# A graph network on one core: the third layer's first row of logits placed between the second layer's last units

**Trace summary.** How to read it: one execution, slowest core, us unless ns; L and a number is a source line. 1 busy time by engine, 2 the same in 40 slices (tenths; PEclk the granted TensorE clock), 3 DMA queues, 4 the chain that set the end, 5 groups by cost and what they waited for, 6 DMA issues and landing times.

```text
span 1815.1 us, 16498 instructions
## 1 busy us (share of the span) xinstructions
PE 1660.2 (91%) x5715; PEld 949.6 (52%) x5732; DVE 1308.6 (72%) x1255; ACT 1015.2 (56%) x819; POOL 316.3 (17%) x241
## 2 busy tenths in 40 slices
PE   5979999999895688789888899999999999999998
PEld 3634444444342577778777764444444444444443
DVE  4798887788878999999999802212299999953331
ACT  2598888887999888788887720000144445500000
POOL 1000000000214101212022103000001010157770
PEclk9989999999998699999899999999999999999999
DMA  9788888887563253334344459888700000099994
GB/s 325 238 290 311 279 284 277 278 291 281 173 206 115 93 186 145 145 140 168 138 163 149 149 191 315 273 285 271 252 0 0 12 0 12 12 309 366 359 363 140
DMA packets 158573, 362.10 MB, mean 199 GB/s; under 512 B 8482, under 2 KB 17570, under 8 KB 154290
## 3 DMA queue, kind: packets, MB, share of 16 engines
q1 hardware_dynamic: 112466, 276.86, 44.0%
q10 hardware_dynamic: 40176, 69.74, 11.7%
q0 software_dynamic: 5872, 14.75, 2.4%
HBM read 355.01 MB, written 6.31 MB: 199 GB/s over the span
## 4 chain that ended last, share of the span: by engine, by line
PE 61%; DVE 16%; issue 11%; ACT 10%; DMA 1%; POOL 1%; SPq 0%; DVEq 0%; ACTq 0%; POOLq 0%
PE ps L446 23%; PE ps L420 11%; PE ps L433 10%; DVE work L1205 6%; PE ps L626 4%; ACT adj_ring L805 4%; PE ps L551 3%; PE ps L559 3%; DVE adj_ring L1133 2%; DVE adj_ring L1130 2%; ACT work_small L801 2%; ACT work L815 1%; DVE work L1209 1%; DVE work L1074 1%; ACT work L801 1%
## 5 line engine op out<-in xcount | busy, mean ns | idle before, releaser
L626 PE MATMUL ps<-work 128*128 128x512 f32 x512 | 261.6, 592 | 1.8 <-issue 0.7
L551 PE MATMUL ps<-ident,adj_ring 128*128 128x128 f32 x1024 | 151.1, 311 | 89.8 <-ACT adj_ring L805 53.5
L420 PE MATMUL ps<-adj_ring,table_a 128*128 128x512 f32 x512 | 230.0, 595 | 1.6 <-DVE table_a L1005 1.6
L559 PE MATMUL ps<-work,table_a 128*128 128x256 f32 x1024 | 227.9, 381 | 2.6 <-ACT table_a L723 2.6
L446 PE MATMUL ps<-adj_ring,table_b 128*128 128x512 f32 x512 | 223.5, 593 | 1.6 <-POOL work L1328 1.6
L446 PE MATMUL ps<-adj_ring,table_a 128*128 128x512 f32 x512 | 221.3, 592 | 0.8 <-ACT table_a L901 0.7
L559 PEld LDWEIGHTS ps<-work,table_a 128*128 128x128 f32 x1024 | 193.3, 191 | 28.4 <-ACT table_a L723 3.0
L433 PE MATMUL ps<-work,table_b 128*128 128x512 f32 x432 | 197.6, 604 | 11.0 <-ACT work L765 11.0
L551 PEld LDWEIGHTS ps<-ident,adj_ring 128*128 128x128 f32 x1024 | 136.1, 161 | 105.1 <-ACT adj_ring L805 56.7
L1298 POOL TENSOR_TENSOR small<-small,columns 128x4 f32<-128x4 f32 x16 | 57.8, 3615 | 638.1 <-DVE small L1025 638.1
L446 PEld LDWEIGHTS ps<-adj_ring,table_a 128*128 128x128 f32 x512 | 96.7, 190 | 120.0 <-issue 120.0
(11 more groups left out here) (169 smaller groups left out, 2145.6 us busy)
## 6 DMA issues: line engine op xcount, KB each, us to landing
adj_ring<-in_adjT SPq DMA_DIRECT2D x192, 1024.0 KB, 6.7
adj_ring<-in_adjT ACTq DMA_DIRECT2D x64, 1024.0 KB, 5.5
adj_ring<-in_adj SPq DMA_DIRECT2D x32, 2048.0 KB, 7.7
work<-in_inlT SPq DMA_DIRECT2D x8, 512.0 KB, 12.8
x_feat<-in_x SPq DMA_DIRECT2D x4, 512.0 KB, 10.9
f_bc<-f_row SPq DMA_DIRECT2D x1, 2048.0 KB
table_plain<-h_stage POOLq DMA_DIRECT2D x8, 256.0 KB, 4.0
table_a<-table_plain POOLq DMA_DIRECT2D x1, 2048.0 KB, 15.4
```

The costliest lines, as they stand in the source:

```text
L420: mm = nc.tensor.matmul(bank(0), Ga[:, CT * c + k, :], A[:, n % STREAMS, k * BW:(k + 1) * BW], start=False, stop=c == NC - 1 and k == CT - 1)
L551: mm = nc.tensor.transpose(turn[q % 2][:, t, :], row_of(r)[:, j * P:(j + 1) * P], ident[:, :])
L559: mm = nc.tensor.matmul(acc(g, h * 256, 256), Ga[:, j, :], src[:, j - NT // 2 * part, :], start=j == 0, stop=j == NT - 1)
L626: nc.tensor.matmul(bank(b), z_st[u], zT[:, j * BW:(j + 1) * BW], start=True, stop=False)
```

**Starting point.**

| what | value |
|---|---|
| median of 3 runs | 1815.67 us (1815.29 to 1816.45) |
| the profiled execution | 1816.8 us, span 1815.1 us |
| busy share of the span: TensorE, VectorE, ScalarE | 91%, 72%, 56% |
| logits, product (L1130), mean of one of 32 | 4480 ns |
| logits, leaky (L1138), mean of one of 32 | 4416 ns |
| mask (L1069, half as many columns), mean of one of 64 | 2285 ns |
| penalty (L801) at 575.70 us | 3.69 us |
| first row's logits begin, second row's begin | 579.53 us, 592.99 us |

**Reference program.**

```python
# layer 2: a kernel of the distances, times the features
h = z @ W + B
mask = (dist_matrix < CUTOFF) & ~jnp.eye(N, dtype=bool)
r = jnp.where(mask, dist_matrix, 1.0)
sens = jnp.exp(-(1.0 / r - 1.0 / mu[0]) ** 2 / (2.0 * sigma[0] ** 2))
S = jnp.where(mask, sens, 0.0)
return S @ h
...
# layer 3: attention; inlayer2 is an input of its own
in_fts = jnp.einsum('ne,he->nh', inlayer2, W1)
f1 = in_fts @ w2 + b2
f2 = in_fts @ w3 + b3
logits = f1[:, None] + f2[None, :]
logits = adj_mat * logits
bias_mat = -1000000000.0 * (1.0 - (adj_mat > 0).astype(jnp.float32))
coefs = jax.nn.softmax(jax.nn.leaky_relu(logits, 0.01) + bias_mat, axis=1)
vals = coefs @ inlayer
...
h = jnp.maximum(_layernorm(x, axis=-1), 0.0)
x = x + _L1_gnn_ref(h, adj, ...)
h = jnp.maximum(_layernorm(x, axis=-1), 0.0)
x = x + _L2_gnn_ref(h, L2_gnn_inlayer2, adj, ...)
```

**Patch.**

`f2_bc` leaves the ring at unit 40 and no longer at unit 50, so that it is loaded once 40 units are multiplied, ahead of the rows' own loads. ScalarE makes the first row's penalty between `inverse(52)` and `kernel(51)`. VectorE makes the first row's logits as six half operations of 2048 columns, one behind each of the units 53 to 58, with the row's maximum put together from two halves. The loop of the third layer then starts its logits at the second row.

```diff
--- before.py
+++ after.py
@@ -47,10 +47,12 @@
 TURN_LAG = 5
 WIDE = 6
 AHEAD = 2
+FIRST_LOGITS = 52
 UNITS = ([(c, i) for c in range(NC - 1) for i in range(WIDE)] + [(c, WIDE) for c in range(NC - 1)]
          + [(NC - 1, i) for i in range(WIDE + 1)] + [(c, WIDE + 1) for c in range(NC)])
 NU = len(UNITS)
-PART_OF = [k % PARTS if k < 5 * PARTS else (k - 5 * PARTS) % LAST_PARTS for k in range(NU)]
+WIDE_RING = 4 * PARTS
+PART_OF = [k % PARTS if k < WIDE_RING else (k - WIDE_RING) % LAST_PARTS for k in range(NU)]
 BEFORE = [max((j for j in range(k) if PART_OF[j] == PART_OF[k]), default=None) for k in range(NU)]
 LAST_OF_PART0 = max(k for k in range(NU) if PART_OF[k] == 0)
 RESULT_AT = [3, 8] + [WIDE * b + PARTS - 8 for b in range(2, NB)]
@@ -120,6 +122,7 @@
         nmean4 = sm[:, 252:256]
         mx, nm = sm[:, 240:244], sm[:, 244:248]
         negmx = sm[:, 248:252]
+        mx_half = col[:, 20:22]
         (b0_c, b31_c, wf1_c, wf2_c, mu_c, sg_c, bf1_c, bf2_c, one_c, mhalf_c, half_c, tiny_c,
          imu_c, sg2_c, nk_c, nimu_c, lnbig_c, imu2_c, nki_c) = (col[:, i:i + 1] for i in range(19))
         ve1, nmean1, rstd1, nmr1 = (wide[:, 32 * i:32 * (i + 1)] for i in range(4))
@@ -224,6 +227,7 @@
         stream_in = [sem(f"stream_in{u}") for u in range(STREAMS)]
         raw_in = [sem(f"raw_in{u}") for u in range(RAWS)]
         consts = sem("consts")
+        first_mx = sem("first_mx")
         dconst = sem("dconst")
         chunk_in = [sem(f"chunk_in{c}") for c in range(NC)]
         row_in = [sem(f"row_in{s}") for s in range(RS)]
@@ -335,14 +339,13 @@
             def load_row(r):
                 sp.dma_start(row_of(r), adj_v[:, r, :]).then_inc(row_in[r % RS], 16)
 
+            sp.wait_ge(used[1], WIDE_RING)
+            sp.dma_start(f2_bc[:, :], f2_row.partition_broadcast(P)).then_inc(f2_moved, 16)
             for r in range(NT):
                 if r < 2:
                     stream_slot_free(NB * NC - 4 + 2 * r)
                     stream_slot_free(NB * NC - 3 + 2 * r)
                 elif r < RS:
-                    if r == 2:
-                        sp.wait_ge(used[1], 5 * PARTS)
-                        sp.dma_start(f2_bc[:, :], f2_row.partition_broadcast(P)).then_inc(f2_moved, 16)
                     sp.wait_ge(r_log, NU - 2 * (RS - 1 - r))
                 else:
                     sp.wait_ge(p_turned, 4 * (r - RS + 1))
@@ -773,6 +776,17 @@
                     act.wait_ge(y_rows[1], i)
                 nc.scalar.activation(yT[:, :], acc1(i), ACT.Copy).then_inc(acc_copied[1], 1)
 
+            def penalty(r):
+                act.wait_ge(row_in[r % RS], 16 * (r // RS + 1))
+                if r >= 2:
+                    act.wait_ge(mx_ok, r - 1)
+                elif r == 1:
+                    act.wait_ge(used[1], LAST_OF_PART0 + 1)
+                else:
+                    act.wait_ge(g_ok[0], NB)
+                    act.wait_ge(deg_mm, NB)
+                nc.scalar.activation(pen[r % 2], row_of(r), ACT.Exp, scale=-STEEP, bias=lnbig_c).then_inc(pen_ok, 1)
+
             act.wait_ge(dconst, 8)
             for k in range(NU):
                 for b in range(NB):
@@ -783,22 +797,13 @@
                     if k == TURNED_AT[b]:
                         copy_turned(0, b)
                 inverse(k)
+                if k == FIRST_LOGITS:
+                    penalty(0)
                 if k:
                     kernel(k - 1)
                 if k - TURN_LAG - 1 in LAST_OF[0:WIDE + 1]:
                     copy_result1(LAST_OF.index(k - TURN_LAG - 1))
             kernel(NU - 1)
-
-            def penalty(r):
...
             def weights(r):
                 act.wait_ge(l_ok, r + 1)
@@ -831,7 +836,6 @@
                 nc.scalar.activation(hs_flat, epi2, ACT.Copy).then_inc(g4_st, 1)
 
             act.wait_ge(dinv_ok, 1)
-            penalty(0)
             penalty(1)
             for b in range(WIDE):
                 normal_rows(1, b, table_a)
@@ -1083,6 +1087,44 @@
                 add_rows(1, i)
                 row_stats(1, i)
 
+            def first_half(h):
+                return row_of(0)[:, N // 2 * h:N // 2 * (h + 1)]
+
+            def first_products(h):
+                if h == 0:
+                    dve.wait_ge(f1_ok, 1)
+                    dve.wait_ge(f2_moved, 32)
+                    dve.wait_ge(row_in[0], 16)
+                    dve.wait_ge(pen_ok, 1)
+                op = nc.vector.scalar_tensor_tensor(first_half(h), f2_bc[:, N // 2 * h:N // 2 * (h + 1)],
+                                                    f1_col[:, 0:1], first_half(h), ALU.add, ALU.mult)
+                if h:
+                    op.then_inc(t_ok, 1)
+
+            def first_penalised(h):
+                dve.wait_ge(t_ok, 1)
+                op = nc.vector.tensor_tensor_reduce(out=first_half(h), in0=first_half(h),
+                                                    in1=pen[0][:, N // 2 * h:N // 2 * (h + 1)], scale=1.0,
+                                                    scalar=-3.0e38, op0=ALU.subtract, op1=ALU.max,
+                                                    accum_out=mx_half[:, h:h + 1])
+                if h:
+                    op.then_inc(mx_ok, 1)
+
+            def first_leaky(h):
+                dve.wait_ge(mx_ok, 1)
+                if h == 0:
+                    nc.vector.tensor_scalar(mx[:, 0:1], mx_half[:, 0:1], mx_half[:, 1:2], None, ALU.max)\
+                        .then_inc(first_mx, 1)
+                nc.vector.scalar_tensor_tensor(first_half(h), first_half(h), SLOPE2, first_half(h),
+                                               ALU.mult, ALU.max)
+                if h == 0:
+                    dve.wait_ge(first_mx, 1)
+                    nc.vector.tensor_scalar(negmx[:, 0:1], mx[:, 0:1], -1.0, None, ALU.mult).then_inc(nm_a, 1)
+                else:
+                    dve.wait_ge(nm_a, 1)
+                    nc.vector.scalar_tensor_tensor(nm[:, 0:1], mx[:, 0:1], -SLOPE2, negmx[:, 0:1],
+                                                   ALU.mult, ALU.min).then_inc(l_ok, 1)
+
             first_table(0)
             first_table(1)
             for c in range(NC):
@@ -1120,6 +1162,12 @@
                     row_stats(0, NB - 1)
                 if k == first_unit + 6:
                     table1(NB - 1)
+                if k in (FIRST_LOGITS + 1, FIRST_LOGITS + 2):
+                    first_products(k - FIRST_LOGITS - 1)
+                if k in (FIRST_LOGITS + 3, FIRST_LOGITS + 4):
+                    first_penalised(k - FIRST_LOGITS - 3)
+                if k in (FIRST_LOGITS + 5, FIRST_LOGITS + 6):
+                    first_leaky(k - FIRST_LOGITS - 5)
                 if k - TURN_LAG - 2 in LAST_OF[0:WIDE + 1]:
                     end_block1(LAST_OF.index(k - TURN_LAG - 2))
 
@@ -1153,10 +1201,9 @@
                 row_stats(2, b)
 
 
-            dve.wait_ge(f1_ok, 1)
-            dve.wait_ge(f2_moved, 32)
             for r in range(NT):
-                logits(r)
+                if r:
+                    logits(r)
                 if r == 1:
                     end_block1(NB - 1)
                 if r >= BT and r % BT == 2:
```

**Effect.** New time over old: 1.0042, so close to no change.

The changed kernel takes 1823.62 us (median of 7 runs, 1821.27 to 1826.5) against 1815.69 us (7 runs, 1815.03 to 1816.91): ratio 1.0042, 95% interval 1.0030 to 1.0053. It is slower by 7.9 us; the profiled execution is 1823.59 us with a span of 1821.9 us, 6.8 us above that of before. The profiled execution of the kernel before (1816.8 us) lies 1.1 us above the median of that kernel, which is the rest of the 7.9 us.

The account below looks back on a forecast made before the run. VectorE bounds both sides: 3.6 us penalty plus 13.9 us half operations less 7.0 us idle end the second layer 10.5 us later (9.9 unit by unit), the exponential 5.9, the third row 5.4; forecast 1821.0 us, between 1816.0 and 1824.5.

Parts of the forecast that it names:

- the prediction's step: On ScalarE, the first row's exponential comes 5.9 us later: 9.9 less 3.6 for the penalty and 0.4 of idle.
- The step that VectorE had no room for the inserted work: VectorE, second layer's last units: 13.9 us of half operations meet 7.0 us idle; with 3.6 us penalty, end 9.9 us later.
- The way to the other side: Third layer: last block's result comes early enough, VectorE keeps 13.46 - 9.9 = 3.5 us, 1812.1 us; chance of faster 0.13.

**Why the prediction was right, and the term it left out.**

The prediction was slower, 1821.0 us with a range of 1816.0 to 1824.5 us; measured were 1823.62 us against 1815.69 us, a ratio of 1.0042. The measured time is 2.6 us above the forecast: 1.3 us are a term that the prediction left out, and 1.1 us are the distance of the medians (7.9 us) less that of the traces (6.8 us), as the profiled execution of the kernel before was 1.1 us slower than its median.

**The main cause.** The change makes VectorE wait for the last block's result of the second layer. In the changed kernel VectorE finishes the second row's logits at 604.3 us, 2.2 us sooner than before, and stands idle for 8.85 us, until TensorE has turned that result. So the third row begins 6.7 us later than before. From there to the end both kernels take as long (1206.1 and 1206.2 us), so the span grows by 6.8 us. Shown by experiment: with the turn of the result moved ahead of the first row's turns on TensorE, and nothing else, the changed kernel took 1817.05 us, ratio to the kernel before 1.0003 (0.9993 to 1.0012). The same move in the kernel before changed nothing (1.0002, 0.9993 to 1.0012), so it isn't a gain that the order brings by itself.

**Why the result comes late.** TensorE can't turn it before the first row's 32 turns, because those stand ahead of it in its program. By the Trainium skill, "PSUM — Partial Sum Buffer", section "Engine vs sequencer instructions", matmuls start and complete in program order; the trace agrees, in that the result's copy was ready at 600.4 us and TensorE, idle until 604.12 us, turned it only at 612.10 us. The turns wait for the first row's exponential on ScalarE, which comes 7.2 us later than before (600.28 against 593.11 us), because everything on ScalarE hangs on the end of the second layer's units: that end is 11.3 us late, less 3.6 us for the penalty that ScalarE no longer has to make there and 0.4 us of idle time used up, which makes 7.3. This was the prediction's step too, with 5.9 us for 7.2.

**The step that VectorE had no room for the inserted work: right.** The six half operations were forecast to fill 7.0 us of idle time in the last units and to push the rest back, with 3.6 us more for the penalty on the saturated ScalarE; 9.9 us in all. The last square begins 11.3 us later (582.59 against 571.32 us), and the first finished block is added with no wait, where there had been 2.68 us.

**The term that was left out: 1.3 us.** The prediction took the row term's earlier load, and the ring of parts shortened for it, as free. In the changed kernel it goes out at 464 us with both rows' loads behind it, 6 MB in the stretch where the units' own loads are needed. Those took 10.3 us in the median and up to 18.0 us, against 5.4 us before; one mask waited 6.41 us, ScalarE was idle for 1.26 us, and the inserted work began with the square of unit 53 at 509.81 us, 4.9 us later than before, where 3.6 us had been forecast. All that follows is off by the same amount: 11.3 for 9.9 us, 7.2 for 5.9 us, 6.7 for 5.4 us. This attribution rests on the traces. With both rows loaded ahead of the row term in the changed kernel the mask's wait vanished and the square came 0.9 us sooner; the other 0.4 us stayed, now as a wait of ScalarE for TensorE to be done with a part of the shorter ring. The time (1824.12 us, 5 runs between 1818.9 and 1824.5) can't resolve either. In the kernel before, the earlier load and the shorter ring alone cost nothing that can be measured (ratio 1.0004, 0.9995 to 1.0014), as their delay went into the wait for TensorE, which shrank from 2.68 to 1.22 us. By the traces they cost something only together with the inserted work, which had used that wait up.

On such a collision the Trainium skill says, in "DMA: Bandwidth & Descriptors", section "Queues, rings and completion order", that each DMA engine takes turns between the queues that have work, a packet at a time. The longer landing times (10.3 against 5.4 us in the median) agree with that; no run here tells the sharing itself from a plain lack of bandwidth.

**The way to the other side: refuted, and smaller than said.** The prediction gave 3.5 us of gain, 1812.1 us, if the last result came early enough. With the result turned first it did come early enough, and the time was that of the kernel before. In that kernel the second row began only 1.8 us sooner than before (591.17 against 592.99 us), and two waits for penalties, 0.94 and 0.98 us, took this up: the fourth row began at 622.71 us, against 622.44 us before. ScalarE is late as well, and the prediction didn't count that for VectorE.

**What stays open.** No run takes out the penalty on ScalarE or the half operations on VectorE by themselves, so how the late end of the second layer divides between them rests on the traces. Why the changed kernel with its rows loaded first took from 1818.9 to 1824.5 us is seen for the fastest execution only: of the 4.7 us by which its span is shorter than that of the changed kernel, about 1.4 us were there ahead of the loads that were moved (its first row's load goes out at 432.89 us, and the same load at 434.41 us in the kernel before), 0.9 us arose in the loads and 2.1 us in the turns.

**What to carry to other kernels.**

Moving work of the bound engine into an earlier stage can gain at most the idle time that it finds there; here 14 us of work met 7 us of idle time, and the rest pushed back the end of that stage, from which the other engines start. Before such a move, list what else starts at that end and in what order each engine has to do it: a small instruction behind a long one in an engine's program (here the turn of one result behind 32 turns) becomes the new wait as soon as its input is late against the engine that needs it. A load moved sooner is free only as long as a wait behind it can take its delay in.

**What the runs showed of the hardware.**

The same 16 turns of 128 x 128 on TensorE took 3.68 us in the kernel before and in the changed kernel, and 2.00 us in the second half of the turns in the fastest run of the changed kernel with the rows loaded first; they had taken 3.34 us in the first half there. In the changed kernel too, 16 later turns, at 638.12 us, took 1.91 us. This is the granted clock: in the windows below, the third number from the end of each row is its mean as a share of 2.4 GHz. The first fence is of the changed kernel, the second of the one with the rows loaded first; the columns are the stretch in us, its length, busy time and instructions of TensorE, weight loads, VectorE, ScalarE and GpSimd, the granted clock, the DMA share and GB/s.

```profile
576.00:590.00 14.00, 13.52 (x27) 5.95 (x28) 8.09 (x23) 12.31 (x6) 6.47 (x4) 0.78 0.40 150
590.00:600.00 10.00, 0.82 (x2) 0.00 (x0) 9.16 (x5) 10.00 (x26) 0.00 (x0) 0.79 0.00 0
600.00:615.00 15.00, 8.17 (x36) 7.41 (x36) 5.88 (x7) 13.16 (x13) 0.00 (x0) 0.57 0.12 28
```

```profile
576.00:590.00 14.00, 12.56 (x24) 5.00 (x22) 7.72 (x14) 12.31 (x10) 6.17 (x4) 0.83 0.40 150
590.00:600.00 10.00, 0.00 (x0) 0.00 (x0) 9.93 (x5) 10.00 (x22) 0.00 (x0) 0.55 0.00 0
600.00:615.00 15.00, 6.09 (x38) 5.56 (x39) 7.77 (x14) 14.72 (x14) 3.48 (x1) 0.73 0.38 140
```

From 600 to 615 us the mean was 0.57 in the first, most of it at the lower level of 1.2 GHz, and 0.73 in the second; in both TensorE had stood still for 13.3 us before the turns. In windows of 2 us the granted clock of the second is 0.50 from 602 to 604 us, 0.83 from 604 to 606 and 1.00 from 606 to 608: it came back to 2.4 GHz during the turns. In the first it is 0.50 in each window from 596 to 612 us, and 0.76 from 612 to 614, when the weights' turns were over. As the result's turn waits behind the turns, this is worth 8.85 - 6.79 = 2.1 us of VectorE's wait. Why the clock came back sooner in one is not shown, and the two are different kernels, so whether it differs between executions of one kernel isn't either.
